# Attention and routed experts on eight cores: loads moved behind the query swap, routing and expert work moved between steps

## The chip, the cores and the metric

The kernel runs on the 8 cores of one Trainium2 chip. Each core does a quarter of the query rows of one of the two sequences, with no exchange between cores. The metric is the device time in microseconds of the slowest core.

## What is computed

A layer norm, then causal attention with 16 heads of 64 (keys and values come from a latent of 64), a mixture of experts, and the residual, all in float32. Cut to what matters:

```python
xn = layernorm(x)                                  # x: (2, 1024, 128)
q = rope(xn @ wq.T); lat = xn @ w_kv_down.T        # 16 heads of 64; latent of 64
k = rope(lat @ w_k_up.T); v = lat @ w_v_up.T
attn = softmax(causal(q @ k.T / 8)) @ v @ wo.T
scores = sigmoid(xn @ gate_weight.T)               # 16 experts in 4 groups
combine = top4_of_best_2_groups(scores) * 2.5      # normalised weights
moe = sum_e combine[:, e] * (silu(xn @ up[e]) @ down[e])
out = x + attn + moe + silu(xn @ shared_up) @ shared_down
```

## The kernel before, in words

Each core owns 256 query rows, in 8 chunks of 32. Attention runs in 16 steps `u`: four groups of four heads (`QUADS`, `n`), and in each four pairs of chunks, a short one (`r` = 0) with few key blocks and a long one (`r` = 1). Every engine has its own program in order, written out by hand, and semaphores tie them together. The loops run over `k`, and step `k` is a row of a software pipeline:

- PE: `scores(k+1)`, then `project(k-4)`, `fill(k,0)`, `weigh(k-3)` (probabilities times latent rows), `fill(k,1)`.
- DVE: `row_max(k+1,0)` (adds the mask, takes the row maximum), `fill(k,0)`, `turn_probs(k)` (a 32x32 transpose of the step's probabilities), `fill(k,1)`, `row_max(k+1,1)`.
- ACT: `softmax_exp(k+1,0)`, `copy_output(k-3)` (PSUM to `oT`), `fill(k,1)`, `scale_rows(k-3)` (projected rows times 1/sum), `softmax_exp(k+1,1)`.
- SP issues the DMAs: `exchange(k)` carries turned probabilities to `probT`, which `weigh(k)` reads, and `swap_queries(n)` makes `qx_swap`, a copy of the turned queries `qx` with the halves of the partitions exchanged, which `scores` reads.

`fill(u, slot)` holds all other work. `pieces_at` gives the head group's projections: five pieces of group n+1 (`z` = 0 for queries, 1 to 4 for keys) fall into steps -1 to 1, 3 to 5 and 7 to 9; PE makes a piece in PSUM banks 6 and 7, DVE multiplies it by the rotary factors (`turn_piece`), and Pool adds the two products (`combine`, `make_keys`). Steps 2, 6 and 10 and later have no piece. The routing (`route_scores` to `route_inverse` on DVE, `route_groups` to `route_weights` on Pool) is spread over six steps from `ROUTE_AT`. Its result `comb3` is transposed on PE, copied to `cT` by ACT, spread over the hidden rows by `spread(p)` on PE (p = 0 to 3, banks 7 and 6 in turn, so that `spread(p)` waits for `gate(p-2)`), and multiplied into `hid` by `gate(p)` on DVE. `expert_down(part)` then gathers 20 products in banks 6 and 7. `fold_rows` adds the attention rows there, and one DVE operation adds the residual.

Before the steps come the layer norm, the first projections, and the first keys (`first_keys`, `turn_first_keys`, `add_keys`). Matmuls on a zeroed tile (`heat_made`) run while the first loads are in flight. `scores(0)` waits for `in_q`, the landing of `qx_swap`, and for the keys.

## Time and profile before

| | us |
|---|---|
| median of 2 runs | 128.20 (128.12 to 128.27) |
| the profiled execution's own time | 126.17 |
| its span on the slowest core (core 4) | 124.2 |
| spans of the eight cores | 119.6 to 124.2 |
| PE busy in core 4's span | 104.5 (84%) |
| DVE, ACT, Pool busy | 84.4, 54.1, 39.9 |

The profiled execution takes 2.0 us more than its span, and the median is 2.0 us above the profiled execution. A matmul in float32 stands in the profile as two passes, so that four matmuls count as x8.

### The profile page before, as it was taken

The numbers are of one execution on the slowest core, as the hardware profiler recorded it, in microseconds if no ns is written. First come the engines' busy times: TensorE is split into PE (matmuls) and PEld (weight loads), VectorE is DVE, ScalarE is ACT, GpSimd is POOL, SyncE is SP. The second block draws the span as 40 slices with busy tenths as digits, with TensorE's granted clock in tenths as the row PEclk, the third lists the DMA queues.
The fourth block names the chain that finished last, engine by engine and source line by source line (L and its number), as shares of the span: only waits on it lengthen the run. The fifth ranks groups of instructions, "written<-read, shape, count | busy, mean of one in ns | idle before, by whom it ended". The sixth has DMA issues, their size and how long they took to land.

```text
span 124.2 us, 3497 instructions; the slowest of 8 cores (119.6 to 124.2 us)
## 1 busy us (share of the span) xinstructions
PE 104.5 (84%) x1390; PEld 65.1 (52%) x1390; DVE 84.4 (68%) x197; ACT 54.1 (44%) x141; POOL 39.9 (32%) x54
## 2 busy tenths in 40 slices
PE   6826998936599979999599889999889899999681
PEld 5505754534254565555246555545536567878460
DVE  0398607571478892979999899999796997760001
ACT  3216152360244435342635654517545844842450
POOL 5000135660123442033365234277922220210400
PEclk9999999999999996799999999999999999999997
DMA  2989999993030436363654635567267645838201
GB/s 61 199 99 319 350 280 362 274 298 142 10 87 3 99 91 144 66 175 76 187 103 111 158 88 140 118 165 187 49 166 175 156 101 133 194 75 232 73 5 42
DMA packets 13600, 17.99 MB, mean 145 GB/s; under 512 B 1936, under 2 KB 10768, under 8 KB 13584
## 3 DMA queue, kind: packets, MB, share of 16 engines
q1 hardware_dynamic: 13152, 17.40, 54.9%
q10 hardware_dynamic: 432, 0.37, 1.3%
q8 instruction: 11, 0.18, 0.7%
q14 instruction: 5, 0.04, 0.1%
HBM read 7.14 MB, written 0.13 MB: 59 GB/s over the span
## 4 chain that ended last, share of the span: by engine, by line
PE 46%; DVE 16%; DMA 16%; issue 9%; ACT 7%; SPq 1%; POOL 1%; ACTq 0%; DVEq 0%
PE ps L418 11%; DMA qx_swap<-qx 9%; PE ps L316 8%; PE ps L441 7%; PE ps L326 7%; DMA wq_sb<-wq 7%; PE ps L451 6%; DVE prod_k L747 5%; DVE prod L723 4%; ACT prob L587 4%; DVE turned L773 3%; PE ps L476 3%; PE ps L369 3%; DVE prob L764 2%; ACT scaled L539 2%
## 5 line engine op out<-in xcount | busy, mean ns | idle before, releaser
L587 ACT ACTIVATE prob<-prob,negmax 128x512 f32<-128x512 f32 (+7 forms) x32 | 24.6, 769 | 10.3 <-DVE negmax L764 10.2
L764 DVE CUSTOM_DVE_ANT_0 prob<-ps,mask 128x512 f32<-128x512 f32 (+7 forms) x32 | 23.7, 742 | 6.5 <-PE ps L418 6.5
L418 PE MATMUL ps<-kx,qx 64*32 64x384 f32 (+3 forms) x256 | 22.3, 466 | 2.8 <-DMA qx_swap<-qx 2.8
L773 DVE STREAM_TRANSPOSE turned<-prob 128x1152 f32<-128x1152 f32 x16 | 21.9, 1370 | 4.0 <-ACT prob L587 3.9
L441 PE MATMUL ps<-probT,lat 128*64 128x128 f32 x288 | 20.6, 279 | 2.5 <-ACT scaled L539 1.6
L441 PEld LDWEIGHTS ps<-probT,lat 128*64 128x64 f32 x288 | 17.1, 136 | 8.0 <-issue 7.7
L326 PE MATMUL ps<-latT,wk_sb 64*64 64x512 f32 (+1 forms) x160 | 17.6, 526 | 3.5 <-DVE prod_k L747 1.6
L915 POOL TENSOR_TENSOR kx<-prod_k 128x1024 f32<-128x1024 f32 x6 | 14.2, 2368 | 16.0 <-DVE prod_k L747 16.0
L418 PE MATMUL ps<-kx,qx_swap 64*32 64x256 f32 (+3 forms) x224 | 18.9, 442 | 0.0
L747 DVE TENSOR_TENSOR prod_k<-ps,rope_k 128x1024 f32<-128x1024 f32 x12 | 14.6, 1221 | 2.4 <-PE ps L326 2.4
L539 ACT ACTIVATE scaled<-ps,rden 128x128 f32<-128x128 f32 x24 | 7.5, 363 | 18.4 <-PE ps L451 18.4
L418 PEld LDWEIGHTS ps<-kx,qx 64*32 64x32 f32 x256 | 8.2, 112 | 13.0 <-issue 8.4
L979 POOL TENSOR_TENSOR acc<-acc,scaled 128x256 f32<-128x256 f32 x10 | 7.3, 729 | 22.1 <-ACT scaled L539 22.0
L901 POOL TENSOR_TENSOR qx<-prod 128x512 f32<-128x512 f32 x4 | 5.1, 1273 | 23.8 <-DVE prod L723 23.8
L451 PE MATMUL ps<-mix,oT 128*32 128x128 f32 (+1 forms) x256 | 11.0, 279 | 1.6 <-ACT oT L539 1.5
L316 PE MATMUL ps<-xT,wq_sb 128*128 128x256 f32 x32 | 9.5, 450 | 1.2 <-DMA wq_sb<-wq 1.2
L451 PEld LDWEIGHTS ps<-mix,oT 128*32 128x32 f32 (+1 forms) x256 | 5.9, 108 | 6.5 <-issue 3.6
L326 PEld LDWEIGHTS ps<-latT,wk_sb 64*64 64x64 f32 x160 | 4.5, 131 | 8.8 <-DVE prod_k L747 2.6
L733 DVE TENSOR_TENSOR prod_k<-ps,rope_k 128x512 f32<-128x512 f32 x8 | 5.2, 686 | 5.3 <-PE ps L326 5.3
L316 PEld LDWEIGHTS ps<-xT,wq_sb 128*128 128x128 f32 x32 | 6.8, 225 | 3.3 <-ACT xT L539 1.5
L883 DVE TENSOR_TENSOR final<-xin,ps 128x256 f32<-128x256 f32 x1 | 0.4, 422 | 10.8 <-PE ps L508 10.8
L539 ACT ACTIVATE oT<-ps 128x256 f32<-128x256 f32 (+2 forms) x20 | 6.2, 328 | 3.7 <-PE ps L441 3.7
(103 smaller groups left out, 122.4 us busy)
## 6 DMA issues: line engine op xcount, KB each, us to landing
probT<-turned SPq DMA_DIRECT2D x64, 144.0 KB, 2.8
rope_k<-c_rope_k SPq DMA_DIRECT2D x4, 256.0 KB, 10.2
qx_swap<-qx SPq DMA_DIRECT2D x8, 128.0 KB, 3.4
wk_sb<-wk SPq DMA_DIRECT2D x1, 768.0 KB, 11.4
wq_sb<-wq SPq DMA_DIRECT2D x1, 768.0 KB, 14.1
up<-e_up SPq DMA_DIRECT2D x1, 640.0 KB, 10.9
down<-e_down SPq DMA_DIRECT2D x1, 640.0 KB, 13.2
wv_sb<-wv SPq DMA_DIRECT2D x2, 256.0 KB, 8.4
```

What stands on the lines that cost most here:

```text
L316: last = nc.tensor.matmul(ps[:, PIECE_BANK + pair, t * NQ:(t + 1) * NQ], wq_sb[:, n, pair, t, :], xT[:, 0:NQ], start=True, stop=True)
L326: last = nc.tensor.matmul(ps[to:to + HD, bank + g, 0:tokens.stop - tokens.start], wk_sb[rows, 4 * n + 2 * pair + i, t, :], latT[rows, tokens],
L418: last = nc.tensor.matmul(places[CHUNK * h:CHUNK * (h + 1), at:at + width], (qx, qx_swap)[g][n % 2][row:row + HD, h // 2, c * CHUNK:(c + 1 ...
L441: last = nc.tensor.matmul(ps[half, out_bank(u), r * P:(r + 1) * P], lat[:, TOKEN_BLOCKS.index(kb), :], probT[s][:, :, place(u, r, kb), :], ...
L451: last = nc.tensor.matmul(ps[CHUNK * h:CHUNK * (h + 1), out_bank(u), (2 + r) * D:(3 + r) * D], oT[u % 2][rows, r, CHUNK * h:CHUNK * (h + 1 ...
L539: return nc.scalar.activation(dst, src, ACT.Copy, scale=scale)
L587: nc.scalar.activation(score_sb(u, r), score_sb(u, r), ACT.Exp, bias=negmax[:, col:col + 1], scale=-1.0, accum_out=den[:, col:col + 1]).th ...
L747: nc.vector.tensor_tensor(prod_k[pair][:, t].rearrange("p g (h n) -> p g h n", h=2), ps[:, PIECE_BANK:PIECE_BANK + 2, :].rearrange("p g (h ...
L764: nc.vector.tensor_tensor_reduce(score_sb(u, r), score_ps(u, r), score_mask(u, r), -HD ** -0.5, 3e38, ALU.add, ALU.min, accum_out=negmax[: ...
L773: nc.vector.transpose(turned[u % SLOTS][:].rearrange("p b i n -> p i b n"), prob[u % 2][:].rearrange("p (i b n) -> p i b n", i=BLOCKS, b=4 ...
L915: nc.gpsimd.tensor_tensor(kx[n % 2][:, pair], prod_k[pair][:, 0], prod_k[pair][:, 1], ALU.add).then_inc(keys_pool, 1)
L979: nc.gpsimd.tensor_tensor(chunk_pair(u), chunk_pair(u), scaled[u % 2][:], ALU.add).then_inc(added, 1)
```

## The change

Five edits, all of them of order and place:

- SP: of the keys' and queries' weights only the parts for head group 1 are loaded ahead of the first swap; the rest (512 KB each) is issued behind it, and three small constants move ahead of the weights.
- PE: seven instead of five matmuls on the zeroed tile.
- Routing begins at step -1 instead of 3. Transposes of `comb3` move from step 10 to (5, slot 1), all four `spread` into step 6, the gates into step 6 and the start of step 7.
- `expert_down` has ten parts of two products in steps 10 to 14, both slots, instead of five parts of four in steps 13, 14 and 15 slot 0.
- ACT: at the end `scale_rows` comes one step later, behind the next `copy_output`, and the last folds wait for one row half at a time.

```diff
-LAST = U - PER_QUAD - 2
-ROUTE_AT = PER_QUAD - 1
+ROUTE_AT = -1
+SPREAD_AT = 2 * PER_QUAD - 2
...
-            sp.dma_start(wv_sb[:, 0:4], wv[:, 0:4]).then_inc(in_mix[0], 16)
-            sp.dma_start(wo_sb[:, 0:4], wo[:, 0:4]).then_inc(in_mix[0], 16)
-            sp.dma_start(wk_sb[:, 4:], wk[:, 4:]).then_inc(in_wk[1], 16)
-            sp.dma_start(wq_sb[:, 1:], wq[:, 1:]).then_inc(in_wq[1], 16)
...
+            sp.dma_start(wq_sb[:, 1], wq[:, 1]).then_inc(in_wq[1], 16)
+            sp.dma_start(wk_sb[:, 4:8], wk[:, 4:8]).then_inc(in_wk[1], 16)
+            sp.dma_start(wv_sb[:, 0:4], wv[:, 0:4]).then_inc(in_mix[0], 16)
+            sp.dma_start(wo_sb[:, 0:4], wo[:, 0:4]).then_inc(in_mix[0], 16)
...
+            sp.dma_start(wq_sb[:, 2:], wq[:, 2:]).then_inc(in_wq[2], 16)
+            sp.dma_start(wk_sb[:, 8:], wk[:, 8:]).then_inc(in_wk[2], 16)
...
+                if (n, z) == (QUADS - 1, 0):
+                    pe.wait_ge(gated, ECH // 2)
...
-            for i in range(5):
+            for i in range(7):
...
-                size = len(products) // 5
+                size = len(products) // 10
...
-                if (u, slot) == (LAST, 0):
-                    pe.wait_ge(rope_dve, pieces_before(QUADS, 0))
+                if (u, slot) == (SPREAD_AT - 1, 1):
+                    pe.wait_ge(rope_dve, pieces_before(QUADS - 1, 0))
...
-                if (LAST, 1) <= (u, slot) <= (LAST + 2, 0):
-                    spread(2 * (u - LAST) + slot - 1)
-                if (U - 3, 0) <= (u, slot) <= (U - 1, 0):
-                    expert_down(2 * (u - U + 3) + slot)
+                if u == SPREAD_AT:
+                    spread(2 * slot)
+                    spread(2 * slot + 1)
+                if U - 6 <= u <= U - 2:
+                    expert_down(2 * (u - U + 6) + slot)
...
-                pe.wait_ge(scaled_done, 2 * u + 2)
                 for r in range(2):
+                    pe.wait_ge(scaled_done, 2 * u + r + 1)
...
+                if k == U + LAG - 1:
+                    scale_rows(U - 2)
                 if k >= LAG:
                     copy_output(k - LAG)
                 fill(k, 1)
-                if k >= LAG:
+                if LAG <= k < U - 1:
                     scale_rows(k - LAG)
+                elif U <= k < U + LAG - 1:
+                    scale_rows(k - LAG - 1)
...
+                if (u, slot) == (SPREAD_AT + 1, 0):
+                    gate(3)
...
-                if (LAST + 1, 0) <= (u, slot) <= (LAST + 2, 1):
-                    gate(2 * (u - LAST - 1) + slot)
+                if (u, slot) == (SPREAD_AT, 0):
+                    gate(0)
+                if (u, slot) == (SPREAD_AT, 1):
+                    gate(1)
+                    gate(2)
```

On PE, from the end of step 6's `project` to the start of step 7's `project`, the kernel before has this (L451 is `project`, L441 `weigh`, L418 `scores`, whose rows of 8 chunks and halves are left to two):

```order
L451 MATMUL ps<-mix,oT0 32x128 x7
L441 MATMUL ps<-probT3,lat 64x128 [waits scaled_done,in_prob3]
L441 MATMUL ps<-probT3,lat 64x128 x8
L418 MATMUL ps<-kx0,qx0 32x384 [waits keys_dve,max_done,keys_pool,in_q0]
...
L451 MATMUL ps<-mix,oT1 32x128 [waits o_copied]
L451 MATMUL ps<-mix,oT1 32x128 x7
L316 MATMUL ps<-xT,wq_sb 128x256 [waits in_wq_rest,rope_dve]
```

The changed kernel has this in the same place (L456, L446, L423 and L319 are the same lines, moved by the edit; L469 is `spread`):

```order
L456 MATMUL ps<-mix,oT0 32x128 x7
L469 MATMUL ps<-cT,sel 128x256 [waits combT_act]
L469 MATMUL ps<-cT,sel 128x256 x3
L446 MATMUL ps<-probT3,lat 64x128 [waits scaled_done,in_prob3]
L446 MATMUL ps<-probT3,lat 64x128 x8
L469 MATMUL ps<-cT,sel 128x256 [waits gated]
L469 MATMUL ps<-cT,sel 128x256
L469 MATMUL ps<-cT,sel 128x256 [waits gated]
L469 MATMUL ps<-cT,sel 128x256
L423 MATMUL ps<-kx0,qx0 32x384 [waits keys_dve,max_done,keys_pool,in_q0]
...
L319 MATMUL ps<-xT,wq_sb 128x256 [waits in_wq_rest,gated,rope_dve]
```

Four spreads now stand in step 6, the last of them behind a wait for a gate and ahead of `scores(8)`, and the query projection of step 7 waits for the last gate.

On DVE the changed kernel has this from the turned probabilities of step 5 to the queries of step 7 (L775 is `row_max`, L784 `turn_probs`, L850 `gate`, L734 `turn_queries`):

```order
L784 STREAM_TRANSPOSE turned1<-prob1 128x9x4x32 [waits in_prob1,exp_done]
L775 ISA prob0,negmax<-ps,mask 128x768 [waits turn_done,scores_done]
...
L775 ISA prob1,negmax<-ps,mask 128x512 [waits turn_done,scores_done]
L775 ISA negmax 128x1
L850 TENSOR_TENSOR hid<-hid,ps 128x512 [waits spread_pe]
L784 STREAM_TRANSPOSE turned2<-prob0 128x9x4x32 [waits in_prob2,exp_done]
L850 TENSOR_TENSOR hid<-hid,ps 128x512 [waits spread_pe] x2
L775 ISA prob1,negmax<-ps,mask 128x640 [waits turn_done,scores_done]
...
L850 TENSOR_TENSOR hid<-hid,ps 128x512 [waits spread_pe]
L734 TENSOR_TENSOR prod<-ps,rope_q 128x1024 [waits rot_done,rope_pe]
```

One gate stands ahead of step 6's turn and two behind it; before, the five operations of `route_best` stood behind it.

On ACT the end of the kernel before is this, from `scale_rows(12)` (L539 is every copy and scaling):

```order
L539 ACTIVATE scaled0<-ps,rden 128x128 [waits added,rden_done,proj_done]
L539 ACTIVATE scaled0<-ps,rden 128x128
L539 ACTIVATE oT1<-ps 128x256 [waits proj_done,pv_done]
L539 ACTIVATE scaled1<-ps,rden 128x128 [waits added,rden_done,proj_done]
L539 ACTIVATE scaled1<-ps,rden 128x128
L539 ACTIVATE oT0<-ps 128x256 [waits proj_done,pv_done]
L539 ACTIVATE scaled0<-ps,rden 128x128 [waits added,rden_done,proj_done]
```

In the changed kernel (L545) every output copy there is ahead of the scaling of the step before it:

```order
L545 ACTIVATE oT1<-ps 128x256 [waits proj_done,pv_done]
L545 ACTIVATE scaled0<-ps,rden 128x128 [waits added,rden_done,proj_done]
L545 ACTIVATE scaled0<-ps,rden 128x128
L545 ACTIVATE oT0<-ps 128x256 [waits proj_done,pv_done]
L545 ACTIVATE scaled1<-ps,rden 128x128 [waits added,rden_done,proj_done]
L545 ACTIVATE scaled1<-ps,rden 128x128
L545 ACTIVATE scaled0<-ps,rden 128x128 [waits added,rden_done,proj_done]
```

The copies of `oT` for steps 13 and 14 no longer stand behind a scaling that waits for PE.

## Rows read from the trace of the kernel before

**Rows 1.** Spans and mean granted TensorE clock, three slowest cores.

```profile
core 3: 122.7 us, clock 0.967
core 4: 124.2 us, clock 0.980
core 7: 123.8 us, clock 0.959
```

**Rows 2.** Timeline of core 4's PE: start, duration, line, tile, idle before.

```profile
1.17 4.63 PE L375 MATMUL ps<-prob 128*128 128x256 f32 x10 [1.17 <-DVE prob L677]
...
8.51 0.66 PE L300 MATMUL ps<-ident,xn 128*128 128x128 f32 x2 [2.70 <-DVE xn L661]
...
10.32 3.54 PE L316 MATMUL ps<-xT,wq_sb 128*128 128x256 f32 x8 [1.16 <-DMA wq_sb<-wq]
...
28.90 0.51 PE L418 MATMUL ps<-kx,qx 64*32 64x384 f32 x1 [2.83 <-DMA qx_swap<-qx]
...
30.14 1.99 PE L316 MATMUL ps<-xT,wq_sb 128*128 128x256 f32 x8
```

**Rows 3.** Timeline, first score matmul of core 3, then of core 7.

```profile
29.00 0.48 PE L418 MATMUL ps<-kx,qx 64*32 64x384 f32 x1 [1.38 <-DVE kx L755]
...
28.52 0.84 PE L418 MATMUL ps<-kx,qx 64*32 64x384 f32 x1 [2.18 <-DMA qx_swap<-qx]
```

**Rows 4.** DMA issues of 17 to 32 us, core 4: size, median us to landing.

```profile
qx_swap<-qx SPq DMA_DIRECT2D x2, 128.0 KB, 9.8
wv_sb<-wv SPq DMA_DIRECT2D x1, 256.0 KB, 8.2
```

**Rows 5.** Timeline of core 4, routing on DVE, and Pool's key addition.

```profile
57.35 0.15 DVE L790 TENSOR_TENSOR route<-route 128x16 f32<-128x16 f32 x1
...
58.29 1.23 DVE L764 CUSTOM_DVE_ANT_0 prob<-ps,mask 128x1024 f32<-128x1024 f32 x1
...
66.47 2.38 POOL L915 TENSOR_TENSOR kx<-prod_k 128x1024 f32<-128x1024 f32 x1 [2.10 <-DVE prod_k L747]
...
67.77 1.10 DVE L810 TENSOR_SCALAR route<-route 128x8 f32<-128x8 f32 x1
```

**Rows 6.** Timeline of core 4, step 6 and its surroundings.

```profile
65.17 1.22 DVE L747 TENSOR_TENSOR prod_k<-ps,rope_k 128x1024 f32<-128x1024 f32 x1
...
66.20 0.51 PE L418 MATMUL ps<-kx,qx 64*32 64x384 f32 x1
...
68.14 0.62 ACT L539 ACTIVATE acc<-ps,rden 128x128 f32<-128x128 f32 x2 [1.39 <-PE ps L451]
...
69.77 0.94 ACT L587 ACTIVATE prob<-prob,negmax 128x768 f32<-128x768 f32 x1 [1.01 <-DVE negmax L764]
...
70.12 0.51 PE L418 MATMUL ps<-kx,qx 64*32 64x384 f32 x1
...
70.83 1.38 DVE L773 STREAM_TRANSPOSE turned<-prob 128x1152 f32<-128x1152 f32 x1 [0.42 <-ACT prob L587]
```

**Rows 7.** Groups by line on core 4: busy us, mean ns of one.

```profile
L839 DVE TENSOR_TENSOR hid<-hid,ps 128x512 f32<-128x512 f32 x4 | 2.7, 666 | 0.0
...
L464 PE MATMUL ps<-cT,sel 128*128 128x256 bf16 x8 | 1.6, 278 | 0.0
```

**Rows 8.** Timeline of core 4's PE, step 12.

```profile
94.82 0.61 PE L418 MATMUL ps<-kx,qx 64*32 64x512 f32 x1
...
97.53 1.28 PE L441 MATMUL ps<-probT,lat 128*64 128x128 f32 x18 [0.51 <-ACT scaled L539]
```

**Rows 9.** Chain of waits of core 4, its end: start, us, what.

```profile
109.56 0.78 PE ps L451 x16
110.34 1.09 PE ps L476 x8
...
115.70 0.62 PE ps L451 x16
...
117.29 0.64 PE ps L451 x16
```

More of the change, by code:

```diff
@@ L203, in block_kernel @@
             sem, "in_xq in_xa in_xb in_tok in_up in_down in_ident in_rope_q in_sel in_consts".split())
-        in_wk, in_wq, in_mix = ([sem(f"{name}{part}") for part in ("_first", "_rest")]
-                                for name in ("in_wk", "in_wq", "in_mix"))
+        in_wk, in_wq = ([sem(f"{name}{part}") for part in ("_first", "_second", "_rest")]
+                        for name in ("in_wk", "in_wq"))
+        in_mix = [sem(f"in_mix{part}") for part in ("_first", "_rest")]
         in_rope_k = [[sem(f"in_rope_k{half}{t}") for t in range(2)] for half in range(2)]
@@ L312, in project_queries @@
             def project_queries(n):
-                pe.wait_ge(in_wq[min(n, 1)], 16)
+                pe.wait_ge(in_wq[min(n, 2)], 16)
                 for pair in range(2):
@@ L471, in expert_down @@
                     pe.wait_ge(in_down, 16)
-                    pe.wait_ge(gated, ECH // 2)
+                    pe.wait_ge(rope_dve, pieces_before(QUADS, 0))
                 products = [(i, c) for i in range(QT) for c in range(CH)]
-                size = len(products) // 5
+                size = len(products) // 10
                 for i, c in products[part * size:(part + 1) * size]:
@@ L630, in _ @@
                 fill(k, 1)
-                if k >= LAG:
+                if LAG <= k < U - 1:
                     scale_rows(k - LAG)
+                elif U <= k < U + LAG - 1:
+                    scale_rows(k - LAG - 1)
                 if k + 1 < U - 1:
                     softmax_exp(k + 1, 1)
+            scale_rows(U - 1)
         @block.vector
```

4 lines of the change are left out of this document (2 added, 2 removed).

## The prediction

> **What bounds the kernel now.** I read the cores first, because the metric is the slowest of them. Three cores end within 1.5 us of one another [rows 1]. Their first score matmul is a good mark: it starts at 28.90 on core 4, 29.00 on core 3 and 28.52 on core 7 [rows 2, 3]. What follows it takes 124.2 - 28.9 = 95.3 us on core 4, 123.8 - 28.52 = 95.3 on core 7, and 122.7 - 29.0 = 93.7 on core 3. So there are two levels of the remainder, 1.6 us apart. Core 7's first score pass takes 0.84 us where core 3's takes 0.48 [rows 3], so that one of them at least has lost its clock for a stretch.
>
> Then the waits in front of that mark. Cores 4 and 7 wait for the landing of `qx_swap`, 2.83 and 2.18 us; core 3 waits 1.38 us for the keys that DVE adds [rows 2, 3]. The swap is thus not the only thing in the way.
>
> From there on I read the timeline step by step, by the starts of the score matmuls. In the steps with pieces, PE and DVE hand work to each other; in the steps without, PE should set the pace; at the end, PE and ACT do. Step 6 takes 70.12 - 66.20 = 3.92 us [rows 6], step 12 from 94.82 to the end of the weighing near 98.8, about 3.9 [rows 8]. The chain of waits ends with PE work, except for one gap: `project(13)` starts at 115.70 and takes 0.62, `project(14)` starts at 117.29 [rows 9]. In that gap of 0.97 ACT scales and then copies.
>
> **The front: swap and warm-up.** The edit takes 1 MB out of the way of the swap. It need not save all the time of that: with the swap early, the cores wait for the keys, as core 3 does. That is a wait of 1.38, so core 4 gains 2.83 - 1.38 = 1.45, core 7 gains 2.18 - 1.38 = 0.80, core 3 nothing. The spans by this alone would be 122.8, 123.0 and 122.7: the slowest core gains 1.2. If core 7 also keeps its clock, it gains up to 1.6 more, but cores 3 and 4 hold the maximum at 122.8. The loads issued behind the swap are wanted only from step 3 on, and SP's two more issues come where it has nothing to do until the first exchange; I cost them at nothing, and if that cover were gone they would cost the query projection of step 3 its start.
>
> The five warm-up matmuls run at the low level: ten passes in 4.63 us are 0.46 each, and the query projection after them takes 3.54 us for eight passes where the same eight take 1.99 once the clock is at 2.4 GHz [rows 2]. Seven matmuls last to about 1.17 + 14 x 0.46 = 7.6, still before the transposes at 8.51, so they delay nothing on core 4. If the clock is then high, the projection saves up to 3.54 - 1.99 = 1.55 us; if not, nothing. Behind it stand other things that may be late: the normalised rows, the load of the experts' weights, which PE waits for next. I take a quarter of it on the slowest core, 0.4, and keep 0 and 1.5 as ends.
>
> The Trainium skill ("TensorE: Matmul & The Clock Gate", Part 1) says that the engine is slow by default, that sustained activity releases the clock and idleness takes it back. The trace agrees: slow passes at 1.17 and slow ones again at 10.32 behind 2.70 us of idling [rows 2]. By that rule longer heating could give the whole 1.55 on a core, or be lost again in the idle time that is left.
>
> Front: -1.2 - 0.4 = **-1.6**, between 0 and -3.
>
> **Routing early.** In step 3 the seven operations of `route_pairs` hold up the row maximum behind them from 57.35 to 58.29, 0.94 us [rows 5], and PE is waiting for DVE there. They leave, but `route_places` (one operation) and `route_inverse` (three, with their waits about 0.5) come into steps 3 and 4. In the first steps, where they go, DVE has idle time of its own before each piece; I cost them at 0 to 0.3, as the row maximum that they delay has a copy and an exponential of ACT to hide behind. The relief carries to the last piece of group 2, which DVE now ends at 65.17 + 1.22 = 66.39 [rows 6]; I put it some 0.2 earlier, 66.2. There the new transposes of `comb3` wait for just this piece (`rope_dve`, PSUM banks 6 and 7), on PE, ahead of `scores(7)`. Before, PE did not wait for it: it began `scores(7)` at 66.20. With the two transposes (0.3) it begins at about 66.45. So the relief is spent: **+0.25** at the start of step 6.
>
> One row speaks against the early place. At 67.77 a tiny DVE operation takes 1.10 us, while Pool's key addition runs from 66.47 to 68.85 [rows 5]. The same pair can meet in step 1 after the change, where keys are added too. The Trainium skill ("SBUF — State Buffer", Who interferes with whom) states that such a DVE operation and one of Pool exclude each other for the whole instruction, whichever issues first; the trace agrees. By that rule the routing pays up to 1.1 once or twice in the first steps, which is a rival below.
>
> **Step 6, spreads and gates.** This is the term that decides. PE's program in step 6 is now `scores(7)`, `project(2)`, two spreads, `weigh(3)`, `spread(2)`, `spread(3)`, and only then `scores(8)`. `spread(3)` waits for `gate(1)`, which DVE does behind `turn_probs(6)`; that waits for `softmax_exp(6,1)`, which ACT does behind `scale_rows(2)`, which waits for `project(2)`. Counted from the start of `scores(7)`: `scores` and `project` until ACT can scale, 68.14 - 66.20 = 1.94; scaling 0.62; the exponential 0.94 and its accumulator and hand-over, together 1.1; the turn 1.38 [rows 6]; the gate 0.67; the spread, two passes of 0.28 that overlap, 0.35 [rows 7]. The sum is 6.06, against 3.92 before: **+2.1**. The lower end is the work alone (four spreads, 1.6 us, and nothing for the wait) less what PE idled in this step before, 3.92 less scores 1.2, project 0.65 and weighing 1.28, some 0.8: +0.8; the upper end, with every hand-over 0.15 longer, +2.8.
>
> In step 7 the query projection waits for `gate(3)`, which DVE does behind two row maxima. Before, it stood behind an output copy at about the same distance from `scores(8)`. I take **+0.15**. The key pieces, `turn_queries` and so on follow in the same order and take the same time, so steps 7 to 9 pass the delay on whole. Middle: 0.25 + 2.1 + 0.15 = **+2.5**, between +0.8 and +3.2.
>
> **Steps 10 to 13.** PE sheds two transposes (0.3), four spreads (4 x 0.4 = 1.6) and two parts of four products (2 x 1.09 [rows 9]); it takes on eight parts of half the size (8 x 0.55 = 4.4). That is 4.1 for 4.4. Each step has a wait for `scaled_done` in front of the weighing, 0.51 behind a spread [rows 8]; behind a half part of 0.55 it is 0.35, so about 4 x 0.15 come back. The gates, 2.7 us of DVE [rows 7], leave these steps, but PE sets the pace there, so they are worth nothing more. **-0.1**, at best -1.0 if DVE was setting it.
>
> In step 14 PE waits for ACT, which has three exponentials before it copies `oT` for `project(11)`. So the half parts that leave step 14 buy nothing.
>
> **The end.** The part between `project(11)` and `weigh(12)`, 1.09 [rows 9], goes. But `weigh(12)` then waits for `scale_rows(11)`, 0.62 and two hand-overs, 0.85. Gain 0.25. With the copies first on ACT, `project(14)` follows `project(13)` at once: the gap from 116.32 to 117.29, 0.97 [rows 9], goes. `weigh(15)` comes next and needs the last exchange; by the issue order that has about a microsecond to spare, less than this gain. The split last fold saves 0.15. Sum **-1.35**, between -0.5 (the exchange is late) and -1.9.
>
> **The sum.** -1.6 + 2.5 - 0.1 - 1.35 = -0.55 on the profiled execution of 126.17, whose span is 124.2. The same step on the median, 2.0 above it: 128.2 - 0.55 = 127.65, I say **127.6**.
>
> **The rivals.**
>
> A. Step 6 does not stall PE: the exponential comes earlier, since DVE is rid of the routing, and later steps win back what is lost. For it: PE idled before in this region anyway, and the exponential came late at 69.77 only because of row maximum and Pool [rows 5, 6]. Against: `scale_rows(2)` precedes it in ACT's program. The middle would cost 0 to +0.8, and the time be 128.2 - 1.6 - 1.45 + 0.2 = 125.3.
>
> B. Slower: the new idle stretches of PE in step 6 (about 1.5 us before `spread(3)`, 0.7 before the query projection) take the clock to 1.2 GHz on the core that is slowest. The difference between the two remainders, 95.3 and 93.7, prices it: +1.6, on a core that had none. It decides against the change when it meets the slowest core of most executions: 127.6 + 1.6 = 129.2.
>
> C. The swap lands as late as now. A load of `wv_sb` issued behind it landed 8.2 us after its issue, the swap's halves took 9.8 [rows 4]: what is queued behind shares the engines, and now 1 MB more is. Then the front gives 0.4 only: 128.8.
>
> D. The early routing collides with Pool's key additions on the way to the first steps' pieces, 1.1 once: 128.7.
>
> **How the numbers follow.** Forecast 0.42, A 0.25, B 0.14, C 0.11, D 0.08. Two per cent is 2.6 us, about what can be told from no change here: faster means below 125.6, slower above 130.8. A's centre lies below 125.6, and the forecast's lower tail (front -3, middle +1.5) reaches it seldom: 0.27 faster. B with a lost front passes 130.8 seldom: 0.05 slower. The rest, 0.68, is no change. The range takes in A's 125.3 with a little below, 124.9, and B with some of C, 129.4.
>
> **What would show it.** The first score matmul of every core waits for `kx`, not `qx_swap`, at 27 to 28 us. The query projection at about 10 us takes 2 instead of 3.5 on some cores. In step 6 PE waits 1.5 us for `gate(1)` before a spread, and `scores(8)` starts 6.1 us after `scores(7)`. Steps 10 to 13 last about 4.4 each. `project(14)` follows `project(13)` without a gap. If step 6 takes under 5 us, the forecast is wrong, and the time falls towards A.

## The result and the profile after

The changed kernel takes 127.88 us (median of 11 runs, 126.89 to 128.25), the kernel before, beside it, 127.05 (10 runs, 124.69 to 128.27). The ratio was 1.0196 [1.0123, 1.0269]. Timed once more, with 13 and 23 runs, it was 127.63 against 127.14, a ratio of 1.004 [0.9997, 1.0084]. The first ratio leaves disturbed runs out, and the lowest of the few left of the kernel before were unusually low (the medians differ by 0.7%). So the change costs between nothing and 2%; the larger sample says 0.4%. Forecast were 127.6 and a gain of 0.55 us: the time came out near that number and the gain did not come. That the two times are close is luck, since the forecast started from 128.2 for the kernel before, the median of two runs, where ten runs give 127.05.

The profiled execution took 126.94 us. Its cores lie closer together than those of [rows 1]:

```profile
core 2: 124.8 us, clock 0.972
...
core 4: 124.8 us, clock 0.972
core 5: 124.9 us, clock 0.957
```

I read it on core 2, whose steps show no dip of the clock from the first score matmul on. The front of its PE timeline (start, us, line, tile, idle before) answers to [rows 2]:

```profile
1.17 5.18 PE L380 MATMUL ps<-prob 128*128 128x256 f32 x14 [1.17 <-DVE prob L688]
10.67 0.66 PE L303 MATMUL ps<-ident,xn 128*128 128x128 f32 x2 [4.32 <-DVE xn L672]
11.80 3.69 PE L319 MATMUL ps<-xT,wq_sb 128*128 128x256 f32 x8 [0.47 <-ACT xT L545]
...
29.10 0.48 PE L423 MATMUL ps<-kx,qx 64*32 64x384 f32 x1 [1.39 <-DVE kx L766]
```

The first score matmul now waits for the keys, on all eight cores. The swap of core 4, 9.8 us in [rows 4], lands in less than half of that (DMA issues, 16 to 32 us):

```profile
qx_swap<-qx SPq DMA_DIRECT2D x2, 128.0 KB, 4.3
```

In all profiles together its halves take 3.3 to 11.5 us with the old order of loads (48 cores) and 2.3 to 6.7 with the new one (88 cores). But the query projection still takes 3.69 us, and the first rows arrive late here: the transposes start at 10.67. The mean start of the first score matmul over the cores is 27.89 us (27.70 before), the latest 29.10 (29.00 before).

From this mark up to the start of step 14, a step that two kernels share takes the same time in both to 0.02 us wherever the clock holds, which makes the steps comparable one by one; only the last stretch, with the store of the result in it, differs by up to 0.35 us between cores. Step k runs from the first matmul of `scores(k+1)` to that of `scores(k+2)`, and `scores(3)` and `scores(4)` follow each other, so that steps 2 and 3 are one number. The medians of undisturbed cores, that is of those whose clock does not dip in these steps, in us:

| kernel | -1 to 1 | 2, 3 | 4 | 5 | 6 | 7 | 8, 9 | 10 to 13 | 14 to end | sum |
|---|---|---|---|---|---|---|---|---|---|---|
| before | 18.44 | 6.74 | 6.47 | 4.06 | 3.92 | 6.80 | 9.30 | 17.97 | 20.0 | 93.7 |
| changed | 18.44 | 7.97 | 5.26 | 4.86 | 5.85 | 7.12 | 9.30 | 18.24 | 18.7 | 95.7 |
| difference | 0 | +1.23 | -1.21 | +0.80 | +1.93 | +0.32 | 0 | +0.27 | -1.3 | +2.0 |

Steps 5 and 6 lose 2.73 us, more than the whole sum; what steps 2 and 3 lose, step 4 gives back. On a core whose clock dips in steps 1 to 3 the change costs less: these three steps take 14.26 to 14.35 us there before and 14.35 to 14.92 in the changed kernel (12.76 and 13.98 without a dip), which makes 0.8 to 1.4 us from the mark on instead of 2.0. Three places of core 2's timeline show how, in the order of time. In steps 2 and 3, DVE does `route_best` (L827 and following) ahead of the row maximum (L775) and of `turn_queries` (L734), for which PE waits:

```profile
51.10 0.21 DVE L827 MAX8 top<-route 128x8 f32<-128x16 f32 x2
...
51.80 1.23 DVE L775 CUSTOM_DVE_ANT_0 prob<-ps,mask 128x1024 f32<-128x1024 f32 x1
...
53.22 1.22 DVE L734 TENSOR_TENSOR prod<-ps,rope_q 128x1024 f32<-128x1024 f32 x1
...
54.49 1.09 PE L329 MATMUL ps<-latT,wk_sb 64*64 64x512 f32 x8 [1.28 <-DVE prod L734]
```

The same place on core 3 of the kernel before, where PE waits 0.18:

```profile
50.50 1.18 DVE L764 CUSTOM_DVE_ANT_0 prob<-ps,mask 128x1024 f32<-128x1024 f32 x1
...
51.89 1.22 DVE L723 TENSOR_TENSOR prod<-ps,rope_q 128x1024 f32<-128x1024 f32 x1
...
53.16 1.09 PE L326 MATMUL ps<-latT,wk_sb 64*64 64x512 f32 x8 [0.18 <-DVE prod L723]
```

In steps 5 and 6 (all engines, core 2 of the changed kernel) the lines answer to [rows 6]:

```profile
64.14 1.22 DVE L758 TENSOR_TENSOR prod_k<-ps,rope_k 128x1024 f32<-128x1024 f32 x1
...
65.42 0.28 PE L502 MATMUL ps<-identb,comb 128*128 128x128 bf16 x2 [0.52 <-DVE prod_k L758]
...
65.63 0.51 PE L423 MATMUL ps<-kx,qx 64*32 64x384 f32 x1
...
69.15 1.38 DVE L784 STREAM_TRANSPOSE turned<-prob 128x1152 f32<-128x1152 f32 x1 [0.37 <-ACT prob L593]
...
70.45 1.25 DVE L850 TENSOR_TENSOR hid<-hid,ps 128x512 f32<-128x512 f32 x2
...
71.16 0.39 PE L469 MATMUL ps<-cT,sel 128*128 128x256 bf16 x2 [1.21 <-DVE hid L850]
```

The transposes of `comb3` wait 0.52 us for the last piece, and `spread(3)` waits 1.21 us for a gate that stands behind the turn. From 65.63 the next scores are 5.85 us away.

The end of core 2's PE timeline, from step 12, answers to [rows 8, 9]. L456 is `project`, L481 a half part of the experts, L446 `weigh`:

```profile
102.82 0.65 PE L456 MATMUL ps<-mix,oT 128*32 128x128 f32 x16
103.39 0.71 PE L481 MATMUL ps<-down,hid 128*128 128x128 f32 x4
104.30 1.28 PE L446 MATMUL ps<-probT,lat 128*64 128x128 f32 x18 [0.20 <-ACT scaled L545]
105.51 0.71 PE L481 MATMUL ps<-down,hid 128*128 128x128 f32 x4
...
111.52 0.78 PE L456 MATMUL ps<-mix,oT 64*32 64x128 f32 x16 [0.73 <-ACT oT L545]
113.13 2.37 PE L446 MATMUL ps<-probT,lat 128*64 128x128 f32 x36 [0.84 <-ACT scaled L545]
...
117.38 1.21 PE L456 MATMUL ps<-mix,oT 128*32 128x128 f32 x32
```

The projections 13 and 14 now follow each other (x32), so the gap of 0.97 in [rows 9] is gone. The idle 0.73 and 0.84 us at 111 and 113 are where the last expert part stood.

### The profile page after: what moved, and what is told of

The parts are those of the page before. It is cut to its first block, busy times and chain, and to the rows that moved or that the text cites. A ratio compares the mean times of both kernels' runs of the same rounds, so it can differ in the third digit from the quotient of the medians.

```text
span 124.9 us, 3507 instructions; the slowest of 8 cores (122.5 to 124.9 us)
## 1 busy us (share of the span) xinstructions
PE 106.9 (86%) x1394; PEld 67.6 (54%) x1394; DVE 84.3 (68%) x197; ACT 53.8 (43%) x141; POOL 40.0 (32%) x54
## 4 chain that ended last, share of the span: by engine, by line
PE 55%; DVE 22%; issue 10%; ACT 6%; DMA 4%; DVEq 0%
PE ps L423 12%; PE ps L446 9%; PE ps L329 9%; PE ps L456 7%; PE ps L319 6%; DVE turned L784 5%; DVE prod_k L758 4%; DMA xin<-xq 4%; PE ps L356 4%; ACT scaled L545 3%; DVE prod L734 3%; PE ps L481 2%; PE ps L364 2%; ACT prob L593 2%; PE ps L374 2%
## 5 line engine op out<-in xcount | busy, mean ns | idle before, releaser
L784 DVE STREAM_TRANSPOSE turned<-prob 128x1152 f32<-128x1152 f32 x16 | 22.0, 1373 | 7.2 <-ACT prob L593 7.1
L775 DVE CUSTOM_DVE_ANT_0 prob<-ps,mask 128x512 f32<-128x512 f32 (+7 forms) x32 | 23.6, 742 | 4.1 <-PE ps L423 4.0
L423 PE MATMUL ps<-kx,qx 64*32 64x384 f32 (+3 forms) x256 | 21.6, 454 | 1.4 <-DVE kx L766 1.4
L446 PE MATMUL ps<-probT,lat 128*64 128x128 f32 x288 | 20.5, 278 | 2.1 <-ACT scaled L545 1.8
L446 PEld LDWEIGHTS ps<-probT,lat 128*64 128x64 f32 x288 | 17.1, 136 | 7.7 <-issue 7.5
L423 PE MATMUL ps<-kx,qx_swap 64*32 64x256 f32 (+3 forms) x224 | 18.3, 432 | 0.0
L545 ACT ACTIVATE scaled<-ps,rden 128x128 f32<-128x128 f32 x24 | 7.5, 364 | 17.1 <-PE ps L456 17.1
L423 PEld LDWEIGHTS ps<-kx,qx 64*32 64x32 f32 x256 | 7.9, 110 | 10.8 <-issue 8.2
L456 PE MATMUL ps<-mix,oT 128*32 128x128 f32 (+1 forms) x256 | 11.1, 279 | 0.7 <-ACT oT L545 0.7
L319 PE MATMUL ps<-xT,wq_sb 128*128 128x256 f32 x32 | 9.7, 457 | 1.4 <-issue 1.0
L456 PEld LDWEIGHTS ps<-mix,oT 128*32 128x32 f32 (+1 forms) x256 | 6.1, 108 | 5.2 <-issue 3.8
L319 PEld LDWEIGHTS ps<-xT,wq_sb 128*128 128x128 f32 x32 | 6.8, 225 | 3.7 <-issue 1.8
L545 ACT ACTIVATE oT<-ps 128x256 f32<-128x256 f32 (+2 forms) x20 | 6.2, 332 | 5.8 <-PE ps L446 5.7
L423 PEld LDWEIGHTS ps<-kx,qx_swap 64*32 64x32 f32 x224 | 6.6, 108 | 1.3 <-issue 0.7
```

The source lines that it names most:

```text
L319: last = nc.tensor.matmul(ps[:, PIECE_BANK + pair, t * NQ:(t + 1) * NQ], wq_sb[:, n, pair, t, :], xT[:, 0:NQ], start=True, stop=True)
L423: last = nc.tensor.matmul(places[CHUNK * h:CHUNK * (h + 1), at:at + width], (qx, qx_swap)[g][n % 2][row:row + HD, h // 2, c * CHUNK:(c + 1 ...
L446: last = nc.tensor.matmul(ps[half, out_bank(u), r * P:(r + 1) * P], lat[:, TOKEN_BLOCKS.index(kb), :], probT[s][:, :, place(u, r, kb), :], ...
L456: last = nc.tensor.matmul(ps[CHUNK * h:CHUNK * (h + 1), out_bank(u), (2 + r) * D:(3 + r) * D], oT[u % 2][rows, r, CHUNK * h:CHUNK * (h + 1 ...
L545: return nc.scalar.activation(dst, src, ACT.Copy, scale=scale)
L775: nc.vector.tensor_tensor_reduce(score_sb(u, r), score_ps(u, r), score_mask(u, r), -HD ** -0.5, 3e38, ALU.add, ALU.min, accum_out=negmax[: ...
```

## Experiments

### One edit at a time

The first four of these kernels were timed in four or six runs each, the fifth in one; what an edit does is read from the steps.

`e1_loads` is the kernel before with only the new order of the loads on SP (the first piece of the diff):

> The kernel before with the new order of loads alone. The prediction's front term says: no core waits for qx_swap any more, the first score matmul waits 1.38 us for kx on all eight cores, and the slowest core gains about 1.2 us where one had waited for the swap. The theory after the result: the first score matmul is then set by the keys, whose time hangs on when the first rows land (it differed by up to 3.3 us between cores in both traces), so that the gain of the slowest core is 0 to 1.2 us, and the remainder from the first score matmul on stays at 93.7 us on a core that keeps its clock. Rival (the swap is late anyway, since more is queued behind it): some cores still show DMA qx_swap as the releaser, and the time is that of the kernel before.

Measured: 125.85 us (6 runs) beside 126.06. All eight cores wait 1.38 to 1.40 us for the keys, none for the swap; the steps are those of the kernel before. The wait is gone, as expected; these times can't tell 0.2 us from noise, and a later pair does better.

`e2_route` is the kernel before with one line changed:

```diff
-ROUTE_AT = PER_QUAD - 1
+ROUTE_AT = -1
```

> The kernel before with the routing begun at step -1 alone; spreads, gates and expert products stay where they were. Theory: route_best now stands ahead of the row maximum and the query turn of step 3, so scores(3) to scores(5) takes 7.97 us instead of 6.74, scores(5) to scores(6) 5.26 instead of 6.47, and nothing later changes: the two cancel, time within 0.3 us of before. Rival 1 (the routing was on the path in steps 3 to 5 and its relief survives): 0.9 us faster. Rival 2 (collisions of DVE and Pool in the first steps): the first three steps, 6.65, 5.77 and 6.02 us, grow by up to 1.1 us.

Measured: 124.84 us (4 runs) beside 126.06, and a sum of 92.9 instead of 93.7. Steps 2 and 3 take 7.97 (+1.23), step 4 5.26 (-1.21), step 7 6.12 (-0.68), steps 10 to 13 17.86 (-0.11). The early routing by itself gains 0.8. I had expected steps 2 to 4 to cancel, as they do, and nothing later to change; the gain is in step 7, which the routing no longer holds up. The first three steps do not grow, so that the collisions of rival 2 cost nothing there.

`e3_spread` adds to that the transposes, spreads and gates in steps 5 to 7 (the pieces with `SPREAD_AT` of the diff):

> As the run with routing at step -1, and the transposes of comb3, the four spreads and the gates moved to steps 5 to 7; expert products stay in five parts in steps 13 to 15, the end of ACT stays as before. Theory: step 5 grows from 4.06 to 4.86 us (transposes wait for the last key piece), step 6 from 3.92 to 5.85 (the last spread waits for a gate behind the turn), step 7 by 0.3; steps 10 and 11 shrink from 4.35 and 4.25 to about 3.95, the wait for scaled rows taking the place of the spreads: sum +3.0 - 0.7 = +2.3 us. Rival (the change lost in the ten parts of the experts and in the clock, not in step 6): within 0.5 us of before.

Measured: 127.47 us (4 runs), a sum of 95.8. Against `e2_route`, step 5 has +0.80, step 6 +1.93, step 7 +1.00, and steps 10 to 13 fall from 17.86 to 16.97. So 3.73 is paid for 0.89: this edit costs 2.8 us and is the change's largest loss. PE's wait for scaled rows ahead of the weighing shows why the steps without spreads win so little: it is 0.51 us behind a spread in `e2_route` and 0.84 without one, so that much of the work that left had stood where PE waits anyway. PE on core 4 of `e2_route`, step 11, and on core 3 of `e3_spread`:

```profile
88.60 1.28 PE L441 MATMUL ps<-probT,lat 128*64 128x128 f32 x18 [0.51 <-ACT scaled L539]
...
93.10 1.17 PE L444 MATMUL ps<-probT,lat 128*64 128x128 f32 x17 [0.84 <-ACT scaled L543]
```

`e4_tail` is the kernel before with ScalarE's order at the end and the split folds alone:

> The kernel before with the end alone: output copies ahead of the scalings on ACT, and the last folds by halves. Theory: project(14) follows project(13) at once (a gap of 0.97 us goes), the last folds save 0.15 us, from the start of scores(15) to the end 20.0 becomes 18.9 us, time 1.1 us less. Rival (the last exchange is late and takes the place of the gap): weigh(15) waits for in_prob, gain under 0.5 us.

Measured: 125.79 us (6 runs); the last stretch takes 18.9 instead of 20.0, all else as before, a sum of 92.6. Step by step the theory holds; of its 1.1 us the two medians show 0.3.

`e5_experts` is `e3_spread` with the ten half parts in steps 10 to 14:

> The run with routing and spreads moved, and now the expert products in ten parts in steps 10 to 14, the end of ACT as before. Theory: a half part ahead of the weighing costs nothing, since it lies in the 0.75 us wait for scaled rows, and one behind it costs 0.64. Steps 10 to 13 take 4.56 each (from 3.92, 3.92, 3.92 and 5.22), which is +1.3 us; step 14 and the end from the start of scores(15), 20.0, become 19.7, since only the wait for scaled rows is left of the part that goes. Rival (DVE sets the pace in steps 10 to 13, so PE's new work is free there): steps 10 to 12 stay at 3.92.

Measured: 132.22 us in the one run that there is, with a sum of 96.8 on the undisturbed cores. Steps 10 to 13 take 18.24 instead of 16.97: each half part behind the weighing costs 0.64 us of PE, and only the one behind the projection fits into PE's wait. The last stretch gains 0.2. The four edits behind the mark thus add up to the whole: -0.8 (routing), +2.8 (spreads), +1.1 (half parts) and -1.1 (tail) are the +2.0 of the table. On five of eight cores the last stretch takes 21.3 or 21.4 instead of 19.8, which nothing in the forecast explains; see below.

`e6_gate1` is the changed kernel with one gate moved:

```diff
                 if (u, slot) == (SPREAD_AT, 0):
                     gate(0)
-                if (u, slot) == (SPREAD_AT, 1):
                     gate(1)
+                if (u, slot) == (SPREAD_AT, 1):
                     gate(2)
```

> The changed kernel with gate(1) ahead of the turn of step 6 on DVE instead of behind it. Theory (the last spread waits for a gate that waits for the exponential and the turn): step 6 falls from 5.85 to between 4.8 and 5.0 us, PE's own work with one wait for scaled rows, and step 7 is unchanged or 0.3 longer, as gate(2) and gate(3) stay where they were. Time 0.7 to 1.0 us less than the changed kernel in the same call. Rival (step 6 is set by PE's added work, not by the wait): step 6 stays above 5.6.

Measured: 126.85 us, a ratio to the kernel before of 0.9937 [0.9888, 0.9987]. Step 6 falls from 5.85 to 4.46, step 7 rises from 7.12 to 7.56: the turn of the probabilities ahead of `gate(1)` is what `spread(3)` waited for, and 0.95 us of the stall can be had back by this alone. Step 6 fell further than the 4.8 to 5.0 of the theory, and step 7 grew by 0.44 where it said 0.3 at most; the time is 0.8 less than that of the changed kernel beside it, as expected.

### The clock in the last step

`e7_after` is the changed kernel once more, timed beside others:

> The changed kernel itself, again, beside the others. Theory: the remainder from the first score matmul is 95.7 us on a core that keeps its clock, 2.0 us over the kernel before, and the loads save the slowest core up to 1 us, so it is 1 to 2 us slower.

Measured: the second pair of times given above, 0.5 us over the kernel before where the theory said 1 to 2. On four of its eight cores the last stretch takes about 20.3 us instead of 18.7. PE's timeline on core 3:

```profile
108.06 0.78 PE L456 MATMUL ps<-mix,oT 64*32 64x128 f32 x16 [0.74 <-ACT oT L545]
109.67 4.03 PE L446 MATMUL ps<-probT,lat 128*64 128x128 f32 x36 [0.84 <-ACT scaled L545]
```

On core 0 of the same execution the same waits stand ahead of it:

```profile
109.52 2.37 PE L446 MATMUL ps<-probT,lat 128*64 128x128 f32 x36 [0.84 <-ACT scaled L545]
```

The stretches of core 3 (us, busy time of the engines, PEclk, DMA share, GB/s) show that this is the clock: the granted share is 1.00 up to 110, and 0.50 from 110.2 to 113.5, within the weighing that began at 109.67.

```profile
104.00:108.00 4.00, 3.12 (x42) 2.40 (x42) 3.22 (x8) 3.37 (x10) 0.73 (x1) 1.00 0.65 150
108.00:110.00 2.00, 1.10 (x22) 0.67 (x24) 1.14 (x2) 0.63 (x3) 0.33 (x1) 1.00 0.52 105
110.20:113.50 3.30, 3.30 (x31) 3.10 (x27) 0.00 (x0) 0.43 (x2) 0.20 (x1) 0.50 0.89 234
```

On core 3 the clock went to 1.2 GHz behind two short idles, and the 36 passes took 4.03 us; on core 0 it did not, and they took 2.37. The Trainium skill ("TensorE: Matmul & The Clock Gate", Part 1) says that idleness takes the clock back; core 3 agrees, core 0 with the same idle stretches does not.

I took the missing expert part for the cause and put it back into the second idle stretch. `e13_last_part`:

```diff
-                if U - 6 <= u <= U - 2:
+                if U - 6 <= u <= U - 2 and (u, slot) != (U - 2, 1):
                     expert_down(2 * (u - U + 6) + slot)
+                if (u, slot) == (U - 1, 0):
+                    expert_down(9)
```

> The changed kernel with the tenth part of the expert products at the start of step 15 instead of in step 14. Theory (the clock falls on some cores in the last step because TensorE idles twice, 0.74 and 0.84 us, around the last projection, with nothing of the experts to fill it): no core shows the last 36 weighing matmuls at 4.03 us, the stretch from the start of step 15 to the end is 18.7 to 19.3 on every core, none at 20.2, and step 14 is 0.6 shorter, so the rest stays at 95.1 to 95.7. Rival (the drops come from something else, and the kernels that did not show them were lucky): 2 or 3 of 8 cores still show 20.2.

Measured: 127.33 us, a ratio of 1.0034 [0.9991, 1.0078]. My theory fell in this form. Step 14 did not become shorter, since PE waits there for ACT, and two of eight cores still take 20.3. PE's timeline on core 3:

```profile
107.46 0.78 PE L456 MATMUL ps<-mix,oT 64*32 64x128 f32 x16 [1.38 <-ACT oT L547]
...
109.07 4.04 PE L446 MATMUL ps<-probT,lat 128*64 128x128 f32 x36 [0.20 <-ACT scaled L547]
```

The idle time had only moved: 1.38 + 0.20 is the same 1.58 as 0.74 + 0.84. What a part in one slot gives, its absence in the other takes. The parts of four products fill both. `e15_parts_of_four` is the changed kernel with the experts in five parts in steps 13 to 15, as before:

> The changed kernel with the expert products left in five parts of four, in steps 13 to 15 as before. Theory (TensorE's idle time of 1.58 us around project(11), which these parts fill, is what takes the clock away in the last step; and a half part behind the weighing costs 0.64 a step): no idle stretch of TensorE in steps 14 and 15 before weigh(12), no core of 8 with a weigh(12) of 4.0 us; steps 11 to 13 take 3.92 to 4.24 each and step 14 5.2 to 5.5; the rest from the first score matmul to the end is 94.5 to 94.7 on undisturbed cores (95.7, or 97.3 with the drop, in the changed kernel); the ratio to the kernel before is 0.99 to 0.995. Rival (the drops hang on the early spreads or the tail's order): 2 to 4 of 8 cores still show 4.0 us.

Measured: 126.28 us, a ratio of 0.99 [0.9825, 0.9975]. Steps 10 to 13 take 16.97, the last stretch 18.9 on all eight cores, the sum is 94.6 to 94.7. PE on core 3 goes without idle time into the weighing:

```profile
109.33 1.16 PE L482 MATMUL ps<-down,hid 128*128 128x128 f32 x8
110.42 2.40 PE L447 MATMUL ps<-probT,lat 128*64 128x128 f32 x36
```

Over all profiles, the kernels with half parts show the slow weighing on 14 of 48 cores (the changed kernel's two profiles 5 of 16, `e5_experts` 5, `e6_gate1` 1, `e13_last_part` 2, `e10_after_idle` 1), those with parts of four on none of 88, where it takes 2.40 throughout. Between this run and the changed kernel the parts are the only difference, and neither the early spreads (`e3_spread`) nor the new tail (`e4_tail`) shows the slow weighing as long as the parts of four are there. The idle time around `project(11)` is thus what lets the clock fall; why it does so on some cores and not on others is not shown. So the half parts cost twice: 1.27 us in steps 10 to 13, and 1.5 to 1.7 at the end on the cores that the clock meets.

### Where the routing stands on DVE

`e9_best` is the kernel before with the new loads, the early routing, the new tail and folds, and `route_best` behind the reciprocals of step 1:

```diff
-                if (u, slot) == (ROUTE_AT + 3, 1):
-                    route_best()
...
+                if k == ROUTE_AT + 2:
+                    route_best()
```

> The kernel before with the new order of loads, the new end of ACT and the folds by halves, the routing from step -1, and route_best put behind the reciprocal of step 1, where DVE waits for scores(3) anyway; spreads, gates and expert parts as before. Theory: scores(3) to scores(5) returns from 7.97 to 6.74 us and scores(5) to scores(6) stays 5.26, step 7 stays 6.12 (from 6.80), the end 18.9 (from 20.0): the remainder is 93.7 - 1.2 - 0.7 - 0.1 - 1.1 = 90.6 us, the time 3 us (2.4%) less than before. Rival (step 3's growth is not from the place of route_best): scores(3) to scores(5) stays near 8, remainder 91.8.

Measured: 123.06 us, a ratio of 0.9671 [0.9602, 0.974]; the sum is 91.0 to 91.3. Steps 2 and 3 take 7.24: better than 7.97, but not the 6.74 of before that I had expected. DVE and Pool on core 2 show the rest:

```profile
44.38 2.35 POOL L923 TENSOR_TENSOR kx<-prod_k 128x1024 f32<-128x1024 f32 x1 [2.56 <-DVE prod_k L755]
...
45.69 1.07 DVE L818 TENSOR_SCALAR route<-route 128x8 f32<-128x8 f32 x1
46.68 1.08 DVE L772 CUSTOM_DVE_ANT_0 prob<-ps,mask 128x896 f32<-128x896 f32 x1
```

An operation on eight columns takes 1.07 us, until Pool's key addition ends at 46.73, and the row maximum stands behind it. This is the pair of [rows 5] in the place that rival D named. `e12_both_idle` has seven warm-up matmuls, and `route_ranks` too behind the reciprocals:

```diff
-                if (u, slot) == (ROUTE_AT + 2, 1):
-                    route_ranks()
...
                 if k == ROUTE_AT + 2:
+                    route_ranks()
                     route_best()
```

> The kernel before with the new load order, seven warm-up matmuls, the routing from the first step on but with its two parts (the row's ranks and its best two) behind the reciprocals of step 1 rather than ahead of DVE's row maxima, the split folds and ScalarE's order in the tail; the expert products stay as before. In e9_best step 3 took 7.24 us instead of 6.74 because a routing step on DVE ran beside GpSimd's key addition and took 1.07 us. Theory (DVE and GpSimd exclude each other there): step 3 returns to 6.74 to 6.9, the rest from the first score matmul to the end is 90.6 (91.1 in e9_best), the whole 3.5 to 4% below the kernel before. Rival (step 3 is longer because DVE has more work before the query transposes, wherever it stands): step 3 stays at 7.2, the rest is 91.1 and the gain that of e9_best, 3.3%.

Measured: 122.81 us, a ratio of 0.9676 [0.961, 0.9742], steps 2 and 3 at 6.74 to 6.75, the sum 90.6. On core 2 the same operation now stands behind Pool's addition:

```profile
43.22 2.36 POOL L922 TENSOR_TENSOR kx<-prod_k 128x1024 f32<-128x1024 f32 x1 [2.55 <-DVE prod_k L755]
44.35 1.05 DVE L772 CUSTOM_DVE_ANT_0 prob<-ps,mask 128x896 f32<-128x896 f32 x1
...
45.60 0.17 DVE L818 TENSOR_SCALAR route<-route 128x8 f32<-128x8 f32 x1
```

It takes 0.17 us; the row maximum, beside the same addition, is not slowed. The steps are as the theory said, the ratio is not better than that of `e9_best` and misses the 3.5 to 4% of the theory: the 0.5 us is below what the times tell, as a core's front varies by more. The Trainium skill ("SBUF — State Buffer", Who interferes with whom) says that the one of the two that issues first holds the shared ports for its whole instruction; 1.07 beside the addition and 0.17 behind it agree.

`e10_after_idle` is the changed kernel with the edit of `e9_best` alone:

> The changed kernel with only the routing's second part (the best two of a row) moved behind the reciprocals of step 1. Theory: step 3 falls from 7.97 us to 7.2, all other steps stay as in the changed kernel, so the rest from the first score matmul is 94.9 to 95.0 instead of 95.7. Rival (step 3 is longer because of the relief of step 4 and not of the routing's place): 7.97 stays.

Measured: 127.93 us in one run; steps 2 and 3 take 7.24 to 7.25 on the undisturbed cores, the sum is 95.0. The place of `route_best` cost 0.73.

### The front

`e11_heat11` is `e1_loads` with more warm-up, and `e14_best_heat` is `e12_both_idle` with the same edit:

```diff
-            for i in range(5):
+            for i in range(11):
```

> The kernel before with the new load order and eleven warm-up matmuls instead of five (22 passes). Theory (the query projection runs at the low clock where TensorE has idled behind the warm-up): the warm-up runs to about 8.3 us, the query projection takes 2.0 us on most cores instead of 2.6 to 4, and from the first transposes to the first score matmul it is 17.2 to 17.8 us instead of 18.1 to 19.5; the steps from there on as in the kernel before (93.7). Rival (the projection's clock has nothing to do with the warm-up): it takes 2.6 to 4 us on as many cores as with five or seven.

> The kernel of e12_both_idle (new load order, routing from the first step on, placed behind the reciprocals, split folds and ScalarE's order in the tail, expert products as before) with eleven warm-up matmuls instead of seven. Theory (the warm-up's last matmul must stand close to the first real work, or TensorE loses its high clock before the query projection): the query projection takes 2.0 us on at least 5 of 8 cores (2 of 8 in e12_both_idle), the mean from the first transposes to the first score matmul is 17.2 to 17.8 us (18.4 there), and the whole is 0.3 to 0.8 us faster than e12_both_idle's 0.968 of the kernel before, a ratio of 0.960 to 0.966. Rival (the slowest core is set by when its first rows land): the mean falls but the ratio stays at 0.968.

`e16_no_loads` takes the new load order out of `e14_best_heat`:

> As e14_best_heat, but with the loads in the order of the kernel before, so that the pair tells what the load edit is worth. Theory (the 1 MB ahead of the swap costs up to 1.45 us on the cores that it reaches): 1 to 4 cores wait 2 to 4 us for the swapped queries at the first score matmul instead of 1.4 for the keys, and the time is 0.5 to 1.2 us above that of e14_best_heat. Rival (other things set the slowest core): the two times are the same within 0.3.

Measured: `e11_heat11` 124.23 us in one run; `e14_best_heat` 121.04 us, a ratio of **0.9589 [0.9518, 0.966]**, the best version; `e16_no_loads` 122.83, 0.9767 [0.9689, 0.9846]. PE's front on core 0 of `e14_best_heat`:

```profile
1.17 6.71 PE L378 MATMUL ps<-prob 128*128 128x256 f32 x22 [1.17 <-DVE prob L685]
8.89 0.41 PE L303 MATMUL ps<-ident,xn 128*128 128x128 f32 x2 [1.01 <-DVE xn L669]
9.77 1.99 PE L319 MATMUL ps<-xT,wq_sb 128*128 128x256 f32 x8 [0.47 <-ACT xT L542]
```

Twenty-two passes end at 7.88, the engine then idles 1.01 us instead of the 2.70 of [rows 2] or the 4.32 of the changed kernel, and the projection takes 1.99. By the number of warm-up matmuls, over all profiles, the projection takes 2.0 us on 1 of 56 cores with five, 16 of 56 with seven and 21 of 24 with eleven. In `e11_heat11` and in `e14_best_heat` it is 2.0 on seven of eight cores, as both theories had it, and the second rival falls with the ratio. The mean time from the first transposes to the first score matmul is, with the new loads, 19.0 with five, 18.5 with seven and 17.4 with eleven.

The load order is worth more than its wait. PE on core 0 of `e16_no_loads`:

```profile
27.65 0.84 PE L418 MATMUL ps<-kx,qx 64*32 64x384 f32 x1 [3.68 <-DMA qx_swap<-qx]
```

Its swap, in the list of DMA issues from 16 to 32 us:

```profile
qx_swap<-qx SPq DMA_DIRECT2D x2, 128.0 KB, 10.0
```

And that of the same core in `e14_best_heat`:

```profile
qx_swap<-qx SPq DMA_DIRECT2D x2, 128.0 KB, 2.8
```

The first score pass takes 0.84 us instead of 0.48, and the first stretch (step -1) 8.20 instead of 6.65. The stretches of the same core show the clock, 1.00 ahead of the wait and 0.50 behind it:

```profile
23.00:27.00 4.00, 0.98 (x7) 0.80 (x6) 2.07 (x2) 2.08 (x3) 1.73 (x1) 1.00 0.98 268
27.60:30.90 3.30, 3.25 (x34) 1.93 (x35) 0.62 (x2) 0.00 (x0) 0.00 (x0) 0.50 0.59 239
```

With the old load order the first stretch was so long on 12 of 48 cores, all behind waits for the swap of 1.88 to 4.26 us; five more cores waited 2.07 to 2.83 us and kept their clock. With the new order no core waits longer than 1.40, and none of 88 shows it. So the load edit saves the wait, up to 2.9 us (4.26 less the 1.39 for the keys), and behind it 1.4 to 1.7 more on some cores (2.7 and 2.9 on two). The pair differs by 1.8 us in its medians, above the 0.5 to 1.2 that I expected from the wait alone, and the intervals of their ratios do not overlap; five cores wait for the swap for 1.88 to 3.68 us, where I had one to four.

## Why the prediction was wrong, step by step

The sign was wrong: -0.55 forecast, and +0.5 (second timing) to +0.8 us (first) measured in the medians; the ratio of the first pair would be +2.5, and the interval of the second just reaches no change. From the mark on the loss is plain, +2.0 us where the sum had +1.05. Three terms of it failed: the start of step 6 (+0.25, measured +0.82), step 7 (+0.15, measured +0.32) and steps 10 to 13 (-0.1, measured +0.27). A fourth, the experts' part taken out between `project(11)` and `weigh(12)`, was priced without the clock, which costs 1.5 to 1.7 there on 5 of 16 cores. The mechanisms were mostly named, one at another place.

- **The front, -1.6.** The swap behaves as said: all cores wait for the keys, and the load came out of the swap's way (rival C is out: 4.3 and 2.8 us against 9.8 and 10.0). That this is worth more than a microsecond on the slowest core is shown by the last pair, not by the changed kernel's first profile, where the first rows came later (the transposes start at 9.28 us in the mean, 8.58 before) and no core's projection was warm. The second profile has its latest core at 28.33, 0.7 ahead of 29.00. Over all profiles `scores(1)` starts on the latest core at 37.1 us in the mean with the old loads and five warm-up matmuls (five profiles), and at 35.8 with the new loads and seven (seven profiles): 1.3 us, with the clock lost behind the swap in it. Seven warm-up matmuls were about worth the 0.4 taken (19.0 to 18.5). But they do not last until 7.6 as I had worked out from 0.46 a pass: on core 2 the fourteen passes take 5.18 us and end at 6.35, and PE idles the longer behind them. That idle time was named, and is what eats them.
- **Start of step 6, +0.25.** Mis-sized. I took steps 2 and 3 and their relief from core 4, where they take 8.33 us since its clock dips; the undisturbed 6.74 shows that there was no slack before the queries' product. There `route_best`, which I costed at 0 to 0.3, costs 1.23. On cores whose clock dips there, the place of `route_best` costs 0 to 0.7. The relief is 1.21 and came a step later. That left the last piece of group 2 no earlier, and the transposes behind it cost +0.80 in step 5. Steps 2 to 5 sum to +0.82 where I had +0.25.
- **Step 6, +2.1.** Right in mechanism and nearly in size: +1.93, with PE waiting 1.21 for `gate(1)` behind the turn. Rival A (no stall) is out. Moving that gate gave 0.95 back.
- **Step 7, +0.15:** +0.32. Of it -0.68 is the relief by the routing, +1.00 the gates ahead of the queries. I had both too small.
- **Steps 10 to 13, -0.1:** +0.27. My own terms (4.4 taken on, 4.1 shed, 0.6 less of waiting) add up to -0.3, not to the -0.1 that I wrote. The term that failed is the work shed by the transposes and spreads, counted whole at 1.9. With the parts left as they were, the same steps take 16.97, 1.0 less than before, 0.9 of it by this edit: part of that work had stood in PE's wait for scaled rows, which grew from 0.51 to 0.84 us. The half parts took 1.27, less than the 1.6 that I had in effect for them; the one behind the weighing costs its whole 0.64 each time, the one ahead of it lies in the wait.
- **The end, -1.35:** -1.3, by the projection gap as said (`e4_tail` -1.1 by itself), and the exchange was in time.
- **Rival B** (the new idle stretches take the clock, +1.6). Its price is right, 1.5 to 1.7, its place is wrong: not in step 6, where step times are the same to 0.02 us on every core, but in the last step, from the removed part, on 5 of 16 cores. I costed that removal as a gain of 0.25 and did not ask what the idle time does to the clock.
- **Rival D** was right as a mechanism (`e9_best`: 1.07 us). In the changed kernel the place of `route_best` hides it: moving that alone gives 0.73, moving both 1.23.

From the mark on I forecast 0.25 + 2.1 + 0.15 - 0.1 - 1.35 = +1.05, and +2.0 was measured. With the front at the forecast -1.6 that makes +0.4, near the +0.5 of the second timing; but what the front gained in the changed kernel is known only roughly (1.3 above), and the slowest core is often one with a dip, where the steps lose less, or one with the slow weighing, where they lose more. How these share out in the whole time stays open.

## What to carry to other kernels

Take step times from a core whose clock holds, and compare two such cores before reading slack out of one of them: I read it on a core that was 1.6 us slower in just the step that mattered. Where work that fills an engine's waits is moved away, price both the place where it lands (whole, if it stands on the path) and the idle time that it leaves, clock included. Of the parts bundled here the loads, the warm-up, the early routing and the tail gained, the early spreads cost 2.8 us and the half parts 1.1 and, on some cores, the clock; the steps' table told them apart, and the gaining ones, with more warm-up and two routing functions moved by a few lines, are 4% faster than the kernel before.

## What was unexpected of the hardware

- PE's clock fell behind idle stretches of 0.74 and 0.84 us, 0.78 us of work between them, on 5 of the 16 cores of the changed kernel; behind 1.38 and 0.20 it did the same on 2 of 8. With that idle time filled it fell there on none of 88.
- A wait of 1.88 to 4.26 us for one DMA ahead of the first scores cost another 1.4 to 1.7 us behind it (2.7 and 2.9 on two), on 12 of the 17 cores that waited so long; the other five, with 2.07 to 2.83 us, kept their clock.
- The 1 MB that was issued ahead of the swap on the same queue made its 128 KB halves land after 9.8 and 10.0 us instead of 4.3 and 2.8 on the cores shown (7.4 instead of 4.1 in the mean of all). The Trainium skill ("DMA: Bandwidth & Descriptors", Two DMAs through the same engine are not ordered) says that within one queue of one DMA engine the descriptors start in order; the pair of `e14_best_heat` and `e16_no_loads` agrees. A load that is wanted later is then best issued later.
- Dips of the clock in steps 0 to 3, which cost 0.4 to 3.2 us, met some cores of every kernel. What brings them stays open; they are in both kernels alike.
